# Softmax exponentials ahead of the FFN evacuations, and both FFN magnitudes at the end of the chunk

## The chip, the cores and the metric

The kernel runs on all 8 cores of one Trainium2 chip. Each core computes one batch element, with no exchange between cores. The metric is the device time in microseconds of the slowest core; lower is better.

## The reference

```python
def reference(x, Wq, Wk, Wv, betas, Wo, theta, phi, theta_noise, phi_noise):
    xn = _layernorm(x)                       # x: (8, 4096, 1024)
    return x + attn(xn, Wq, Wk, Wv, betas, Wo) + ffn(xn, theta, phi, theta_noise, phi_noise)

# attn: H=8 heads of 64, segments of L=256 rows, scanned with a memory
def step(carry, inp):
    mem, z = carry
    q_s, k_s, v_s = inp
    sq = jax.nn.elu(q_s) + 1.0
    att_mem = sq @ mem / (sq @ z)
    sk = jax.nn.elu(k_s) + 1.0
    mem = mem + jnp.einsum('bhlk,bhlv->bhkv', sk, v_s)
    z = z + sk.sum(axis=-2, keepdims=True).transpose(0, 1, 3, 2)
    att_dot = jax.nn.softmax(jnp.einsum('bhik,bhjk->bhij', q_s, k_s) * scale, axis=-1)
    att = att_dot @ v_s
    att = gate * att_mem + (1.0 - gate) * att
    return ((mem, z), att)

def ffn(x, theta, phi, theta_noise, phi_noise):
    real = jnp.einsum('bti,io->bto', x, jnp.cos(theta + theta_noise))
    imag = jnp.einsum('bti,io->bto', x, jnp.sin(phi + phi_noise))
    return jnp.sqrt(real * real + imag * imag)
```

## The kernel before

A core works through its 4096 rows in 16 chunks t of 256 rows, one segment of the attention each; a chunk has two halves u of 128 rows. All five engines run their own written-out program, in order, tied by semaphores that only count up. At the start the weights are loaded and cosine and sine of the FFN weights are made; this takes until about 177 us.

In a chunk, VectorE computes the statistics of layer norm (L496 to L502), ScalarE turns them into scales (L268 to L277), VectorE writes xn_bf (L509), TensorE transposes it (L327), VectorE copies it to xnT_sb (L517). TensorE then makes Q, K and V (L338, L349, L361), and VectorE and ScalarE the elu features. Then comes the stretch that the change touches. For each half u: TensorE makes the scores of the eight heads (L384) into banks 2 to 5; VectorE takes row maxima (L565, L570, signal s_mx); ScalarE makes eight exponentials (L293) and signals s_e1 (L297); VectorE takes reciprocals (L574) and normalises into pr_bf (L581, s_pr); TensorE transposes (L396); VectorE copies into pT_sb (L592, s_pte). The second half's scores wait for the first half's L592, since they use the same banks.

The FFN runs one chunk behind: in chunk t, between scores and transposes of half u, TensorE does the FFN matmuls of half u of chunk t-1 (L120), four groups of eight, two with cos_r and two with sin_r. They have two PSUM banks, pb[6] and pb[7], so group n waits for the evacuation of group n-2 (s_sqf). ScalarE evacuates the groups into fscr (L135, function ffn_evac); GpSimd squares both halves into stage (L237, L241) and adds them (L244, s_ss); ScalarE takes the square root as Ln and Exp, within stage (L143, L146, function ffn_mag, s_mag); VectorE adds the result to out_sb (L152, function ffn_dve, s_r2).

There is one fscr and one stage. So ffn_evac waits for s_ss of the half before, and GpSimd waits for s_r2 of the half before until it writes stage again:

```python
                    if 2 * t + u >= 1:
                        g.wait_ge(s_r2, 2 * t + u)
                    g.wait_ge(s_sqf, 8 * t + 4 * u + 2)
```

Last in a chunk, for each half: TensorE computes local attention (L412), the memory read (L434) and a transpose (L443), VectorE blends (L605 to L630), TensorE applies Wo (L454), and VectorE adds x into out_sb (L642, L645, s_r1). Then TensorE updates the memory (L464, L472) and VectorE begins the next chunk's statistics. SP issues, in order and each behind its wait, the copy of the memory (L169), the load of x for chunk t+2 (L179, behind s_r1) and the write of y for chunk t-1 (L188, behind s_r2 of its second half). After the last chunk the FFN of chunk 15 is done by itself.

Of the kernel before, what the change touches and what calls it, by code (L numbers as in the profile page):

```python
# [20 lines left out]
def build_nc(nch=16):  # L21
# [87 lines left out]
    with es:  # L109
# [18 lines left out]
        def ffn_evac(sc, tf, u):  # L128
            if tf >= 1 or u >= 1:
                sc.wait_ge(s_ss, 2 * tf + u)  # L130
            sc.drain()
            for mi in range(2):
                for half in range(2):
                    sc.wait_ge(s_ff, 8 * tf + 4 * u + 2 * mi + half + 1)
                    sc.activation(fscr[:, 1024 * mi + 512 * half:  # L135
                                       1024 * mi + 512 * half + 512],
                                  pb[6 + half][:, :],
                                  AF.Copy).then_inc(s_sqf, 1)

        def ffn_mag(sc, tf, u):  # L140
            sc.wait_ge(s_ss, 2 * tf + u + 1)
            sc.drain()
            sc.activation(stage[:, 1024:2048], stage[:, 0:1024], AF.Ln,  # L143
                          bias=cbias[:, 2:3])
            sc.drain()
            sc.activation(stage[:, 0:1024], stage[:, 1024:2048], AF.Exp,  # L146
                          scale=0.5).then_inc(s_mag, 1)

        def ffn_dve(v, tf, u):
            ppf = 2048 * (tf % 2)  # L150
            v.wait_ge(s_mag, 2 * tf + u + 1)
            v.tensor_add(out_sb[:, ppf + 1024 * u:ppf + 1024 * u + 1024],  # L152
                         out_sb[:, ppf + 1024 * u:ppf + 1024 * u + 1024],
                         stage[:, 0:1024]).then_inc(s_r2, 1)
# [92 lines left out]
        @blk.scalar  # L247
        def _(sc):
            sc.wait_ge(s_bld, 32)
            sc.activation(grow_bf[:, :], brow[:, :], AF.Sigmoid).then_inc(s_ia, 1)  # L250
            sc.drain().then_inc(s_ia, 1)
            for i in range(2):
                dst = cos_r if i == 0 else sin_r
                for p in range(NTH):
                    sc.wait_ge(s_tl, 32 * (i * NTH + p + 1))
                    if i == 0:
                        sc.wait_ge(s_ig, 1)
                        sc.activation(dst[:, 2048 * p:2048 * (p + 1)],
                                      stage[:, :], AF.Sin,
                                      bias=cbias[:, 0:1]).then_inc(s_ia, 1)  # L260
                    else:
                        sc.activation(dst[:, 2048 * p:2048 * (p + 1)],
                                      stage[:, :], AF.Sin).then_inc(s_ia, 1)
            smv3 = smv[:, :].rearrange("p (u c) -> p u c", c=2)
            for t in range(nch):
                pp = 2048 * (t % 2)
                sc.wait_ge(s_ln, t + 1)
                sc.activation(lnv[:, :], smv3[:, :, 1:2], AF.Ln, bias=cbias[:, 1:2])  # L268
                sc.drain()
                sc.activation(rstd[:, :], lnv[:, :], AF.Exp, scale=-0.5)  # L270
                sc.drain()
                sc.activation(negr[:, :], rstd[:, :], AF.Copy, scale=-1.0)
                sc.drain()
                for u in range(2):
                    sc.activation(negmr[:, u:u + 1], smv[:, 2 * u:2 * u + 1],
                                  AF.Copy, scale=negr[:, u:u + 1])
                sc.drain().then_inc(s_lnc, 1)  # L277
                sc.wait_ge(s_mq, t + 1)
                sc.activation(scr[:, 1024:2048], scr[:, 0:1024],
                              AF.Exp).then_inc(s_eq, 1)  # L280
                sc.wait_ge(s_mk, t + 1)
                sc.activation(scr[:, 3072:4096], scr[:, 2048:3072],
                              AF.Exp).then_inc(s_ek, 1)
                for u in range(2):
                    if t >= 1:
                        ffn_evac(sc, t - 1, u)
                    sc.wait_ge(s_mx, 2 * t + u + 1)
                    for h in range(8):
                        jb = 2 * (h % 2) + (h // 4)
                        ib = (h // 2) % 2  # L290
                        c = 8 * u + 2 * jb + ib
                        sl = pb[2 + jb][:, 256 * ib:256 * ib + 256]
                        sc.activation(e1_bf[:, 2048 * u + 256 * h:  # L293
                                            2048 * u + 256 * h + 256],
                                      sl, AF.Exp, bias=negms[:, c:c + 1],
                                      scale=0.125, accum_out=den[:, c:c + 1])
                    sc.drain().then_inc(s_e1, 1)  # L297
                    if t >= 1:
                        ffn_mag(sc, t - 1, u)
            for u in range(2):  # L300
                ffn_evac(sc, nch - 1, u)
                ffn_mag(sc, nch - 1, u)

        @blk.tensor
        def _(t_):
# [178 lines left out]
        def _(v):  # L484
# [7 lines left out]
            for t in range(nch):  # L492
# [69 lines left out]
                for u in range(2):  # L562
                    v.wait_ge(s_sc, 2 * t + u + 1)
                    for j in range(4):
                        v.reduce_max(negm[:, 8 * u + 2 * j:8 * u + 2 * j + 2],  # L565
                                     pb[2 + j][:, :].rearrange(
                                         "p (i c) -> p i c", c=256),
                                     axis=AX.X, negate=True)
                    v.drain()
                    v.tensor_scalar_mul(negms[:, 8 * u:8 * u + 8],  # L570
                                        negm[:, 8 * u:8 * u + 8],
                                        0.125).then_inc(s_mx, 1)
                    v.wait_ge(s_e1, 2 * t + u + 1)
                    v.reciprocal(rdb[:, 8 * u:8 * u + 8],  # L574
                                 den[:, 8 * u:8 * u + 8])
                    v.drain()
                    for h in range(8):
                        jb = 2 * (h % 2) + (h // 4)
                        ib = (h // 2) % 2
                        c = 8 * u + 2 * jb + ib  # L580
                        li = v.tensor_scalar_mul(  # L581
                            pr_bf[:, 2048 * u + 256 * h:2048 * u + 256 * h + 256],
                            e1_bf[:, 2048 * u + 256 * h:2048 * u + 256 * h + 256],
                            rdb[:, c:c + 1])
                    li.then_inc(s_pr, 1)
                    v.wait_ge(s_pt, 2 * t + u + 1)
                    for j in range(4):
                        src = pb[2 + j][:, :].rearrange(
                            "p (i kt q) -> p i kt q", i=2, kt=2)
                        dst = pT_sb[:, 2048 * u:2048 * u + 2048].rearrange(  # L590
                            "p (kt h q) -> p h kt q", kt=2, h=8)[:, 2 * j:2 * j + 2]
                        li = v.tensor_copy(dst, src)  # L592
                    li.then_inc(s_pte, 1)
                    if t >= 1:
                        ffn_dve(v, t - 1, u)
                for u in range(2):
                    bkA = pb[3] if u == 0 else pb[5]
                    bkB = pb[4] if u == 0 else pb[2]
# [39 lines left out]
                    if t >= 2 and u == 0:  # L638
# [8 lines left out]
                                 x_sb[:, pp + 1024 * u + 512:  # L647
                                      pp + 1024 * u + 1024],
                                 bh1[:, :]).then_inc(s_r1, 1)
            for u in range(2):  # L650
                ffn_dve(v, nch - 1, u)

# [24 lines left out]
```

## Time and profile before

| | |
|---|---|
| median of three runs | 1677.64 us (1675.57 to 1679.18) |
| the profiled execution | 1681.74 us, span 1679.9 us |
| spans of the cores | 1668.8 to 1679.9 us |
| mean granted TensorE clock | 0.741 to 0.749 of full speed |
| TensorE matmul busy | 779.0 us (46%) |
| VectorE busy | 676.4 us (40%) |
| ScalarE busy | 336.5 us (20%) |
| GpSimd busy | 215.9 us (13%) |

The profile is of the slowest core. PE is TensorE, DVE VectorE, ACT ScalarE, POOL GpSimd; ACTq is the sequencer of ScalarE. Busy shares say how much an engine did, the chain and the waits say what the end depended on. A row of the timeline gives start and duration in us, then engine, line, operation, output and input, how many instructions are merged, and in brackets how long the engine had idled and what released it.

### The profile page before, as it was taken

The numbers are of one execution on the slowest core, as the hardware profiler recorded it, in microseconds if no ns is written. First come the engines' busy times: TensorE is split into PE (matmuls) and PEld (weight loads), VectorE is DVE, ScalarE is ACT, GpSimd is POOL, SyncE is SP. The second block draws the span as 40 slices with busy tenths as digits, with TensorE's granted clock in tenths as the row PEclk, the third lists the DMA queues.
The fourth block names the chain that finished last, engine by engine and source line by source line (L and its number), as shares of the span: only waits on it lengthen the run. The fifth ranks groups of instructions, "written<-read, shape, count | busy, mean of one in ns | idle before, by whom it ended". The sixth has DMA issues, their size and how long they took to land.

```text
span 1679.9 us, 14643 instructions; the slowest of 8 cores (1668.8 to 1679.9 us)
## 1 busy us (share of the span) xinstructions
PE 779.0 (46%) x5061; PEld 443.7 (26%) x5125; DVE 676.4 (40%) x1409; ACT 336.5 (20%) x828; POOL 215.9 (13%) x127
## 2 busy tenths in 40 slices
PE   0000336355463645464554636454645555364544
PEld 0000214232232323232323323232323232232322
DVE  0000344443444444454434454444444444543441
ACT  0111211304031212213030312122130303121222
POOL 1101000202011111102020201111020202011112
PEclk9999957667686767677776867776766768576767
DMA  9455100010101001010101010010101010100000
GB/s 176 100 125 125 26 1 27 1 50 2 51 2 51 2 1 52 1 52 0 51 2 51 2 50 2 4 50 0 52 0 51 2 51 2 51 2 25 2 25 25
DMA packets 18121, 56.49 MB, mean 34 GB/s; under 512 B 1217, under 2 KB 5249, under 8 KB 18050
## 3 DMA queue, kind: packets, MB, share of 16 engines
q1 hardware_dynamic: 10050, 34.59, 6.4%
q0 software_dynamic: 8000, 20.97, 6.0%
q8 instruction: 42, 0.69, 0.2%
q14 instruction: 29, 0.24, 0.0%
HBM read 41.98 MB, written 16.78 MB: 35 GB/s over the span
## 4 chain that ended last, share of the span: by engine, by line
PE 45%; DVE 25%; DMA 9%; issue 7%; ACT 6%; ACTq 5%; DVEq 2%; POOLq 0%; POOL 0%
PE pb L120 16%; PE pb L454 6%; PE pb L338 5%; ACTq L297 5%; DVE pT_sb L592 4%; DVE pr_bf L581 4%; PE pb L396 4%; PE pb L361 3%; PE pb L349 3%; DMA stage<-th 3%; ACT e_bf L293 3%; DVE xnT_sb L517 2%; DVE attT_bf L630 2%; DMA stage<-thn 2%; DMA stage<-phn 2%
## 5 line engine op out<-in xcount | busy, mean ns | idle before, releaser
L237 POOL TENSOR_TENSOR stage<-fscr 128x1024 f32<-128x1024 bf16 x32 | 60.5, 1892 | 1246.8 <-ACT fscr L135 1242.9
L396 PE MATMUL pb<-ident_sb,pr_bf 128*128 128x128 bf16 x512 | 59.7, 309 | 226.3 <-DVE pr_bf L581 226.3
L120 PE MATMUL pb<-cos_r,xnT_sb 128*128 128x512 bf16 x496 | 160.4, 489 | 0.9 <-issue 0.2
L327 PE MATMUL pb<-ident_sb,xn_bf 128*128 128x128 bf16 x256 | 29.8, 309 | 275.9 <-DVE xn_bf L509 275.9
L135 ACT ACTIVATE fscr<-pb 128x512 bf16<-128x512 f32 x128 | 76.3, 597 | 347.1 <-PE pb L120 346.9
L454 PE MATMUL pb<-wo_r,attT_bf 128*128 128x512 bf16 x240 | 105.6, 618 | 77.2 <-DVE attT_bf L630 77.2
L574 DVE RECIPROCAL rdb<-den 128x8 f32<-128x8 f32 x32 | 6.5, 203 | 312.9 <-ACTq L297 312.9
L293 ACT ACTIVATE e_bf<-pb,negms 128x256 bf16<-128x256 f32 x256 | 117.0, 491 | 16.6 <-DVE negms L570 16.6
L120 PE MATMUL pb<-sin_r,xnT_sb 128*128 128x512 bf16 x496 | 116.9, 384 | 6.2 <-ACT fscr L135 5.1
L396 PEld LDWEIGHTS pb<-ident_sb,pr_bf 128*128 128x128 bf16 x512 | 52.1, 143 | 241.1 <-issue 241.1
L338 PE MATMUL pb<-xnT_sb,wq_b 128*128 128x256 bf16 x512 | 91.3, 363 | 45.3 <-DVE xnT_sb L517 45.3
L592 DVE CAST pT_sb<-pb 128x512 bf16<-128x512 f32 x128 | 79.5, 684 | 67.8 <-PE pb L396 67.8
L509 DVE TENSOR_SCALAR xn_bf<-x_sb,rstd,negmr 128x1024 bf16<-128x1024 f32 x32 | 24.6, 810 | 193.2 <-ACTq L277 193.2
L327 PEld LDWEIGHTS pb<-ident_sb,xn_bf 128*128 128x128 bf16 x256 | 26.0, 143 | 276.8 <-issue 276.8
L268 ACT ACTIVATE lnv<-smv,cbias 128x2 f32<-128x2 f32 x16 | 4.7, 296 | 437.6 <-DVE smv L502 437.6
L120 PEld LDWEIGHTS pb<-cos_r,xnT_sb 128*128 128x128 bf16 x512 | 58.8, 120 | 97.1 <-issue 70.5
L338 PEld LDWEIGHTS pb<-xnT_sb,wq_b 128*128 128x128 bf16 x512 | 65.3, 130 | 71.0 <-issue 49.1
L565 DVE TENSOR_REDUCE negm<-pb 128x2 f32<-128x512 f32 x128 | 79.5, 684 | 8.9 <-PE pb L384 8.9
L384 PE MATMUL pb<-kT_bf,qT_bf 64*128 64x256 bf16 x256 | 28.1, 352 | 111.5 <-DVE sk_bf L547 67.7
L244 POOL TENSOR_TENSOR stage<-stage 128x1024 f32<-128x1024 f32 x32 | 74.8, 2338 | 4.6
L642 DVE TENSOR_TENSOR out_sb<-x_sb,pb 128x512 f32<-128x512 f32 x32 | 22.0, 688 | 120.9 <-PE pb L454 120.9
L120 PEld LDWEIGHTS pb<-sin_r,xnT_sb 128*128 128x128 bf16 x512 | 50.6, 99 | 67.5 <-issue 10.0
(85 smaller groups left out, 1196.1 us busy)
## 6 DMA issues: line engine op xcount, KB each, us to landing
x_sb<-x SPq DMA_DIRECT2D x16, 1024.0 KB, 6.4
y<-out_sb SPq DMA_DIRECT2D x16, 1024.0 KB, 8.4
stage<-th POOLq DMA_DIRECT2D x4, 1024.0 KB, 6.2
stage<-thn POOLq DMA_DIRECT2D x4, 1024.0 KB, 9.1
stage<-ph POOLq DMA_DIRECT2D x4, 1024.0 KB, 5.4
stage<-phn POOLq DMA_DIRECT2D x4, 1024.0 KB, 8.5
wq_b<-wq POOLq DMA_DIRECT2D x1, 1024.0 KB, 16.9
wk_b<-wk POOLq DMA_DIRECT2D x1, 1024.0 KB, 22.6
```

The lines of the kernel that those rows point to most:

```text
L120: li = t_.matmul(pb[6 + half][:, :], xnT_sb[:, ppf + 256 * dt + 128 * u: ppf + 256 * dt + 128 * u + 128], w_s[:, 1024 * dt + 512 * half: 1 ...
L135: sc.activation(fscr[:, 1024 * mi + 512 * half: 1024 * mi + 512 * half + 512], pb[6 + half][:, :], AF.Copy).then_inc(s_sqf, 1)
L237: g.tensor_mul(stage[:, 0:1024], fscr[:, 0:1024], fscr[:, 0:1024])
L244: g.tensor_add(stage[:, 0:1024], stage[:, 0:1024], stage[:, 1024:2048]).then_inc(s_ss, 1)
L293: sc.activation(e1_bf[:, 2048 * u + 256 * h: 2048 * u + 256 * h + 256], sl, AF.Exp, bias=negms[:, c:c + 1], scale=0.125, accum_out=den[:, ...
L297: sc.drain().then_inc(s_e1, 1)
L338: li = t_.matmul(pb[2 + mt // 2][:, 256 * (mt % 2): 256 * (mt % 2) + 256], wq_b[:, 512 * kt + 128 * mt: 512 * kt + 128 * mt + 128], xnT_sb ...
L396: li = t_.matmul(pb[2 + h // 2][:, 256 * (h % 2) + 128 * kt: 256 * (h % 2) + 128 * kt + 128], pr_bf[:, 2048 * u + 256 * h + 128 * kt: 2048 ...
L454: li = t_.matmul((bh0 if half == 0 else bh1)[:, :], attT_bf[:, 128 * ft:128 * ft + 128], wo_r[:, 1024 * ft + 512 * half: 1024 * ft + 512 * ...
L565: v.reduce_max(negm[:, 8 * u + 2 * j:8 * u + 2 * j + 2], pb[2 + j][:, :].rearrange("p (i c) -> p i c", c=256), axis=AX.X, negate=True)
L581: li = v.tensor_scalar_mul(pr_bf[:, 2048 * u + 256 * h:2048 * u + 256 * h + 256], e1_bf[:, 2048 * u + 256 * h:2048 * u + 256 * h + 256], r ...
L592: li = v.tensor_copy(dst, src)
```

## The change

On ScalarE, in each half, the evacuations of the FFN are issued behind the softmax exponentials instead of ahead of them. The FFN magnitudes of both halves are issued in the second half, behind its evacuations, instead of one at the end of each half. On VectorE, the additions of the magnitudes, one behind each half's copy into pT_sb, are both issued at the end of the chunk, behind the last addition into out_sb. The final FFN behind the last chunk follows the same order on ScalarE. TensorE, GpSimd and SP have the same program as before.

```diff
                 for u in range(2):
-                    if t >= 1:
-                        ffn_evac(sc, t - 1, u)
                     sc.wait_ge(s_mx, 2 * t + u + 1)
                     for h in range(8):
...
                     sc.drain().then_inc(s_e1, 1)
                     if t >= 1:
-                        ffn_mag(sc, t - 1, u)
+                        ffn_evac(sc, t - 1, u)
+                        if u == 1:
+                            ffn_mag(sc, t - 1, 0)
+                            ffn_mag(sc, t - 1, 1)
             for u in range(2):
                 ffn_evac(sc, nch - 1, u)
-                ffn_mag(sc, nch - 1, u)
+            ffn_mag(sc, nch - 1, 0)
+            ffn_mag(sc, nch - 1, 1)
...
                     li.then_inc(s_pte, 1)
-                    if t >= 1:
-                        ffn_dve(v, t - 1, u)
...
                                  bh1[:, :]).then_inc(s_r1, 1)
+                if u == 1 and t >= 1:
+                    ffn_dve(v, t - 1, 0)
+                    ffn_dve(v, t - 1, 1)
             for u in range(2):
                 ffn_dve(v, nch - 1, u)
```

## Rows read from the trace of the kernel before

**Rows 1.** The page, part 4: the chain that ended last, by engine.
```profile
PE 45%; DVE 25%; DMA 9%; issue 7%; ACT 6%; ACTq 5%; DVEq 2%; POOLq 0%; POOL 0%
```
**Rows 2.** Waits: who waited for whom, total us, times, longest us.
```profile
DVE rdb L574 <- ACTq L297: 312.9, 32, 11.1
...
PE pb L396 <- DVE pr_bf L581: 226.3, 32, 9.3
```
**Rows 3.** Timeline of one chunk, from its first scores to the next chunk's.
```profile
841.57 0.62 PE L384 MATMUL pb<-kT_bf,qT_bf 64*128 64x256 bf16 x8 [4.24 <-DVE sk_bf L547]
...
842.12 5.29 PE L120 MATMUL pb<-cos_r,xnT_sb 128*128 128x512 bf16 x16
...
844.86 0.17 DVE L570 TENSOR_SCALAR negms<-negm 128x8 f32<-128x8 f32 x1
...
845.78 0.60 ACT L135 ACTIVATE fscr<-pb 128x512 bf16<-128x512 f32 x1 [5.76 <-PE pb L120]
...
847.25 3.62 PE L120 MATMUL pb<-sin_r,xnT_sb 128*128 128x512 bf16 x15
...
851.46 0.47 ACT L293 ACTIVATE e_bf<-pb,negms 128x256 bf16<-128x256 f32 x1
...
855.33 0.20 DVE L574 RECIPROCAL rdb<-den 128x8 f32<-128x8 f32 x1 [10.29 <-ACTq L297]
...
857.75 1.86 PE L396 MATMUL pb<-ident_sb,pr_bf 128*128 128x128 bf16 x16 [6.88 <-DVE pr_bf L581]
859.72 2.48 DVE L592 CAST pT_sb<-pb 128x512 bf16<-128x512 f32 x4 [2.12 <-PE pb L396]
...
862.35 1.04 PE L384 MATMUL pb<-kT_bf,qT_bf 64*128 64x256 bf16 x8 [2.74 <-DVE pT_sb L592]
...
880.56 2.48 DVE L592 CAST pT_sb<-pb 128x512 bf16<-128x512 f32 x4 [2.12 <-PE pb L396]
...
904.57 0.68 DVE L645 TENSOR_TENSOR out_sb<-x_sb,pb 128x512 f32<-128x512 f32 x1
...
933.73 0.62 PE L384 MATMUL pb<-kT_bf,qT_bf 64*128 64x256 bf16 x8 [4.24 <-DVE sk_bf L547]
```
**Rows 4.** Timeline of the same chunk: the FFN's squares, magnitude and addition.
```profile
851.77 1.89 POOL L241 TENSOR_TENSOR stage<-fscr 128x1024 f32<-128x1024 bf16 x1 [1.63 <-ACT fscr L135]
...
853.81 2.34 POOL L244 TENSOR_TENSOR stage<-stage 128x1024 f32<-128x1024 f32 x1
...
856.28 1.15 ACT L143 ACTIVATE stage<-stage,cbias 128x1024 f32<-128x1024 f32 x1 [1.08 <-POOL stage L244]
857.50 1.06 ACT L146 ACTIVATE stage<-stage 128x1024 f32<-128x1024 f32 x1
...
862.12 1.22 DVE L152 TENSOR_TENSOR out_sb<-out_sb,stage 128x1024 f32<-128x1024 f32 x1
```
**Rows 5.** Timeline of chunk 0, which has no FFN beside it.
```profile
203.60 0.89 PE L384 MATMUL pb<-kT_bf,qT_bf 64*128 64x256 bf16 x8 [4.24 <-DVE sk_bf L547]
...
207.43 0.47 ACT L293 ACTIVATE e_bf<-pb,negms 128x256 bf16<-128x256 f32 x1 [5.37 <-DVE negms L570]
...
230.33 2.48 DVE L592 CAST pT_sb<-pb 128x512 bf16<-128x512 f32 x4 [2.12 <-PE pb L396]
```
**Rows 6.** Windows of 3 us: busy us by engine, then granted clock, DMA.
```profile
851.00:854.00 3.00, 0.00 (x0) 0.00 (x0) 0.00 (x0) 3.00 (x12) 2.09 (x2) 1.00 0.00 0
854.00:857.00 3.00, 0.00 (x0) 0.00 (x0) 1.60 (x7) 1.92 (x7) 2.14 (x1) 0.79 0.00 0
...
896.00:899.00 3.00, 0.59 (x4) 0.35 (x4) 2.09 (x4) 0.00 (x0) 0.00 (x0) 0.62 0.00 0
```
**Rows 7.** Timeline of the end, by engine.
```profile
1645.32 0.68 DVE L645 TENSOR_TENSOR out_sb<-x_sb,pb 128x512 f32<-128x512 f32 x1
...
1674.37 1.23 DVE L152 TENSOR_TENSOR out_sb<-out_sb,stage 128x1024 f32<-128x1024 f32 x1 [12.63 <-ACT stage L146]
...
1661.28 1.01 PE L120 MATMUL pb<-sin_r,xnT_sb 128*128 128x512 bf16 x2 [5.11 <-ACT fscr L135]
```

## The prediction

> **What bounds the kernel now.** I read the page's chain first, then the waits, then one chunk of the timeline, then the clock. No engine is full. The chain that ended last is 45% TensorE, 25% VectorE and 6% ScalarE, with a further 5% of ScalarE's queue [rows 1]: it hops between engines all the time, and a microsecond is worth saving only if it lies on that hop. The waits show the hop that the change touches. VectorE waits 312.9 us in 32 waits for the exponentials (L297, the signal behind them), and then TensorE waits 226.3 us in 32 for the normalised probabilities (L581) [rows 2]: nearly 10 and 7 us in each half of each chunk.
>
> The timeline says why [rows 3]. I count from the first score matmul of a chunk (841.57 = 0). Score maxima are ready at 3.46 (844.86 + 0.17), but the exponentials begin only at 9.89 (851.46): ScalarE first evacuates four FFN groups, one after another as TensorE makes them. The exponentials take 3.87 to VectorE's reciprocal (855.33), and the transposes begin at 16.18 (857.75), though TensorE was idle from 9.30 (847.25 + 3.62). Their copy L592 starts at 18.15, the second half's scores at 20.78, the second half's L592 at 38.99 (880.56). The chunk's last VectorE work is L645, which ends at 63.68; the next chunk's scores start at 92.16 (933.73). Nothing of layer norm waits for anything but L645: VectorE runs in order.
>
> Chunk 0 shows the same stretch without any FFN [rows 5]: 203.60 to 230.33 is 26.73 against 38.99. So all that the FFN costs in the softmax stretch is 12.26 us a chunk. That is the most which any reordering there can win, if the clock stays as it is.
>
> **Part 1: the evacuations go behind the exponentials (ScalarE).** No instruction is added; four L135 per half move behind eight L293. Now the exponentials start about 0.1 after the maxima, at 3.6 (chunk 0: 207.43 - 203.60 = 3.83, with slower scores [rows 5]), and end at 7.5. VectorE's normalisation is done by 9.8 and is no longer what TensorE waits for. What is late next is the FFN itself: it has two banks, so its third group waits for the first evacuation. TensorE finishes the first two groups at 5.8 (5.29 for 16 matmuls from 0.55 [rows 3]) and then idles: first L135 at 7.5, 0.60 long, TensorE again at 8.2. The last two groups take 3.5 at the high clock (3.62 for 15, with the last one's flow-through [rows 3]) and end at 11.7. Transposes: 1.86 at the low clock [rows 3]; at the high one I take 1.2, an estimate from halving the stream. L592 starts at 13.0 instead of 18.15, and the second half's scores, 2.63 later, at 15.6. The second half repeats it: L592 at 28.6 instead of 38.99. **Gain with the high clock kept: 10.4 us a chunk.**
>
> The clock takes part of that back. It is binary in these rows, 1.2 or 2.4 GHz, granted 0.50 or 1.00. TensorE idle since 850.87 still has 1.00 in 851 to 854 and a mean 0.79 in 854 to 857, which puts the fall near 855.7, 4.9 us after the last matmul; but after nothing except short bursts since 893.1 it fell in 896 to 899 (mean 0.62, so near 896.7) [rows 6]. The new pauses in the FFN are 2.4 us in the first half and up to 4 in the second, where the first two groups start nearer the high clock and finish sooner while the exponentials still end 7.5 after the scores. They lie between these two cases. A fall costs what a cold start costs: 5.29 for 16 against 3.62, 1.7 us [rows 3]. No fall: gain 10.4. A fall in each half: gain 7.0. The pauses recur 30 times and the second is long, so I take two thirds of the falls: **gain 8.1 us a chunk.**
>
> The Trainium skill, "TensorE: Matmul & The Clock Gate", section on HAM oscillation, says that a loop of matmul bursts parted by waits is throttled anew in every round. By that rule the gain would be the lower one, 7.0, everywhere (rival B below); the rows above show the fall, but for longer pauses than most of these.
>
> **Part 2: both magnitudes and both adds go to the chunk's end.** This looks like a mere move of 2 x (1.15 + 1.06) on ScalarE and 2 x 1.22 on VectorE [rows 4]; before, they lay beside TensorE's work and cost nothing (L152 at 862.12 ran while the scores of the second half did). But there is one stage buffer. GpSimd waits for s_r2, VectorE's first add, before it writes the second half's squares into stage, and that add now stands behind L645 at the end of the chunk. The second magnitude waits for GpSimd, the second add for the magnitude, and queued behind the second add are the next chunk's statistics, the head of everything. ScalarE, blocked in the same wait, has nothing earlier to do. So these run one after another with TensorE idle, from the moment where L496 would have started:
> first L152 1.22, and 0.20 to GpSimd; L237 and L241, 2.04 apart each (851.77 to 853.81), 4.08; L244 2.34; 0.13 to ScalarE; L143 to L146 1.22 (856.28 to 857.50); L146 1.06; 0.10 to VectorE; second L152 1.16 until the next instruction [rows 4]. Sum 11.51: **cost 11.5 us a chunk.** TensorE's small state matmuls (L464, L472) lie under the first two of these microseconds and hide nothing more. The first magnitude was free long before: its squares are summed in the second half's exponentials.
>
> The DMAs: the y write waits for the second s_r2 on SP as before, and now starts 11 us behind the x load rather than with it; its buffer is used again a chunk later. The state copy L169 stands behind it on SP but is wanted only after the next scores. I cost both at nothing; each has tens of us of cover.
>
> **Sum.** In 14 chunks (1 to 14) the period grows by 11.5 - 8.1 = 3.4: +47.6. Chunk 15 gains 8.1 and then meets the tail. Before, the last L152 ends 30.3 after L645 starts (1645.32 to 1675.60) [rows 7]. After, worked out with the same durations: first FFN evacuation of chunk 15 not before 10.9 (ScalarE still in the old magnitude), the last two groups of that half 11.7 to 17, its sum at 22, the second half's evacuations 22 to 28.4, both magnitudes behind them, the first add at 32, then the 11.5 chain less one add: 42.4. Tail +12.2 - 8.1 = +4.1. The second pair of the last half started at 1661.28 in the row of before, behind the same kind of wait [rows 7]. Total +51.7. The profiled execution took 1681.7 (span 1679.9), 4 above the median of 1677.6, so I add the difference to both: 1733 for such an execution, 1729 against the median.
>
> **Rivals.**
> A. The clock holds through the new pauses: per chunk 11.5 - 10.4 = 1.1, 15.4, tail 1.8: 1695. For it: it stood for 4.9 us of idleness once [rows 6]. Against: the pause follows a cold start and comes twice a chunk.
> B. It falls in each pause: 11.5 - 7.0 = 4.5, 63, tail 5.2: 1746. Were both last pairs cold throughout and the transposes too, it would be 8.2 less gain, about 1815; nothing in the rows keeps TensorE cold through 16 dense matmuls.
> C. Faster: the FFN disappears entirely under the softmax, so that a chunk's stretch is chunk 0's. Gain 12.3 against 11.5 gives -0.8 in each of 14 chunks, tail -0.1: 1667. It decides once the FFN adds less than about 0.4 us per half to chunk 0's stretch (12.3 - 11.5, over two halves). Against it: 32 matmuls at the high clock are 7 us and the exponentials block for 7.5 before the second pair can start.
> D. The serial chain at the end is covered for 3.6 of its 11.5 us, by an overlap that I do not see: +3.4 - 3.6 in 14 chunks and +4.1 behind them, 1679, no change. Against: the one buffer and the in-order queue leave no room.
>
> **Chances.** Forecast 0.45, A 0.18, B 0.22, C 0.06, D 0.09. Range 1692 to 1756, which takes in A and B and leaves C and D out. A measurement here can tell 0.2% (3.4 us) from no change: faster 0.06, same 0.08, slower 0.86.
>
> **What would show it.** L293 starts about 0.1 after L570, and VectorE's wait for L297 falls from nearly 10 to about 4 us each. TensorE's L120 waits for L135, 30 times, 2.4 to 4 us. VectorE's L152 waits for L146 once a chunk, about 9 us, with GpSimd's L237 released by L152 rather than by L135. ScalarE's wait for L502 shrinks, while its wait for L244 appears at the chunk's end. The chunk period goes from 92.16 to about 95.5. I am wrong if that period is under 93, if the wait of L152 is not there, or if the FFN's last pairs keep one clock level throughout.

## The result and the profile after

The changed kernel takes 1722.46 us (median of 8 runs, 1721.26 to 1723.32) against 1676.72 for the one before in the same series: 45.7 us slower, ratio 1.0272 with a 95% interval of 1.0261 to 1.0283. The forecast was 1729, range 1692 to 1756. The profiled execution took 1728.2 us, 5.7 above that median, and has a span of 1726.4 us on its slowest core, core 2, 46.5 more than before.

The chain that ended last, from the page of the changed kernel; the counterpart is [rows 1]:

```profile
PE 35%; DVE 26%; ACT 13%; DMA 8%; issue 7%; POOL 4%; DVEq 4%; POOLq 2%; ACTq 1%
PE pb L120 9%; ACT e_bf L291 7%; PE pb L456 6%; PE pb L340 5%; DVE pT_sb L594 5%; DVE negm L567 3%; PE pb L363 3%; PE pb L351 3%; DMA stage<-th 3%; DVE xnT_sb L519 2%; POOL stage L244 2%; DVE attT_bf L630 2%; DMA stage<-thn 2%; DMA stage<-phn 2%; DVEq L503 2%
```

TensorE has gone from 45% to 35% of the chain: much of the FFN is off it. GpSimd, which was at 0%, has come onto it, with its sum L244. The waits say the same (who waited for whom, total us, times, longest); they answer to [rows 2]:

```profile
POOL stage L237 <- DVE out_sb L152: 585.1, 17, 39.1
...
DVE out_sb L152 <- ACT stage L146: 164.1, 17, 18.2
...
DVE rdb L576 <- ACTq L295: 127.5, 32, 4.4
...
PE pb L120 <- ACT fscr L135: 105.1, 32, 7.8
```

VectorE's wait for the exponentials fell from 312.9 to 127.5 us. TensorE's wait for the probabilities fell from 226.3 to 18.2 us, and in its place TensorE waits 105.1 us, 3.3 each, for evacuations. VectorE waits 164.1 us for the magnitude, and GpSimd is released 17 times by the addition L152 rather than by the evacuation.

ScalarE's wait for the statistics (L502, now L504) fell from 437.6 to 92.4 us, and it now waits 458.8 us for GpSimd's sum L244.

One chunk of the timeline, first half, second half, chunk's end and the start of the next; it answers to [rows 3, 4]:

```profile
859.93 1.05 PE L386 MATMUL pb<-kT_bf,qT_bf 64*128 64x256 bf16 x8 [4.24 <-DVE sk_bf L549]
...
863.92 0.47 ACT L291 ACTIVATE e_bf<-pb,negms 128x256 bf16<-128x256 f32 x1 [5.53 <-DVE negms L572]
...
867.93 1.08 ACT L135 ACTIVATE fscr<-pb 128x512 bf16<-128x512 f32 x2 [0.26 <-issue]
868.07 3.30 DVE L583 TENSOR_SCALAR pr_bf<-e_bf,rdb 128x256 bf16<-128x256 bf16 x8
868.67 5.30 PE L120 MATMUL pb<-sin_r,xnT_sb 128*128 128x512 bf16 x16 [3.04 <-ACT fscr L135]
869.16 1.93 POOL L237 TENSOR_TENSOR stage<-fscr 128x1024 f32<-128x1024 bf16 x1 [40.76 <-ACT fscr L135]
...
877.61 0.62 PE L386 MATMUL pb<-kT_bf,qT_bf 64*128 64x256 bf16 x8 [2.74 <-DVE pT_sb L594]
...
885.32 1.66 DVE L583 TENSOR_SCALAR pr_bf<-e_bf,rdb 128x256 bf16<-128x256 bf16 x8
885.92 5.30 PE L120 MATMUL pb<-sin_r,xnT_sb 128*128 128x512 bf16 x16 [4.13 <-ACT fscr L135]
...
892.22 2.48 DVE L594 CAST pT_sb<-pb 128x512 bf16<-128x512 f32 x4 [5.24 <-PE pb L398]
...
915.54 0.68 DVE L645 TENSOR_TENSOR out_sb<-x_sb,pb 128x512 f32<-128x512 f32 x1
916.14 1.22 DVE L152 TENSOR_TENSOR out_sb<-out_sb,stage 128x1024 f32<-128x1024 f32 x1
...
926.48 1.23 DVE L152 TENSOR_TENSOR out_sb<-out_sb,stage 128x1024 f32<-128x1024 f32 x1 [9.12 <-ACT stage L146]
927.62 0.69 DVE L498 BATCH_NORM_STATS2 stat<-x_sb 128x6 f32<-128x512 f32 x1
...
938.86 5.01 PE L340 MATMUL pb<-xnT_sb,wq_b 128*128 128x256 bf16 x32 [2.81 <-DVE xnT_sb L519]
...
955.51 1.04 PE L386 MATMUL pb<-kT_bf,qT_bf 64*128 64x256 bf16 x8 [4.24 <-DVE sk_bf L549]
```

Before, the statistics followed L645 at once:

```profile
905.16 0.69 DVE L496 BATCH_NORM_STATS2 stat<-x_sb 128x6 f32<-128x512 f32 x1
```

Counted from the first scores: the second L594 now starts at 32.29 (before 38.99), and from there L645 starts after 23.32 (before 24.01). From L645 to the first statistics it is 12.08; before, that was 0.59 (904.57 to 905.16). From the statistics to the next scores it is 27.89 against 28.57. The differences are -6.70, -0.69, +11.49 and -0.68, together +3.42: the period of this chunk went from 92.16 to 95.58. Over the 14 periods from chunk 1 to chunk 15 the mean went from 92.68 to 95.86, by the starts of L268, which is 44.5 us of the 46.5 in span. Core 2 is the slowest: on the other seven cores the mean is 95.17 to 95.54, against 92.36 to 92.72 on the eight cores before.

GpSimd and ScalarE in the same gap at the chunk's end:

```profile
917.57 1.89 POOL L237 TENSOR_TENSOR stage<-fscr 128x1024 f32<-128x1024 bf16 x1 [38.31 <-DVE out_sb L152]
919.60 1.89 POOL L241 TENSOR_TENSOR stage<-fscr 128x1024 f32<-128x1024 bf16 x1
921.63 2.34 POOL L244 TENSOR_TENSOR stage<-stage 128x1024 f32<-128x1024 f32 x1
...
925.32 1.06 ACT L146 ACTIVATE stage<-stage 128x1024 f32<-128x1024 f32 x1
```

It is one file of instructions, each released by the one ahead, while the other engines have nothing: GpSimd had been idle for 38.31 us, though its input was in fscr since the evacuations at 885 to 892.

Windows of the same core (busy us by engine, then granted clock, DMA share, GB/s) over the two pauses in the FFN; they answer to [rows 6]:

```profile
866.00:869.00 3.00, 0.33 (x2) 0.22 (x3) 1.13 (x6) 2.74 (x10) 0.00 (x0) 1.00 0.00 0
869.00:872.00 3.00, 3.00 (x11) 1.08 (x9) 2.37 (x4) 0.61 (x2) 1.93 (x1) 0.67 0.00 0
...
883.00:886.00 3.00, 0.08 (x1) 0.11 (x2) 0.88 (x5) 2.74 (x12) 0.00 (x0) 1.00 0.00 0
886.00:889.00 3.00, 3.00 (x10) 1.11 (x10) 0.98 (x6) 0.76 (x2) 0.00 (x0) 0.68 0.03 5
```

In the pause itself (865.63 to 868.67, and 881.79 to 885.92) the clock still stands at 1.00 as far as these windows show. It falls when TensorE is at work again: a mean of 0.67 in 869 to 872, with TensorE busy throughout, means one microsecond at 1.00 and two at 0.50, so the fall is near 870. The pause is paid for behind it, in the last two groups, 5.30 us each time instead of 3.6.

### The profile page after: what moved, and what is told of

It reads as the page before. It is cut to its first block, busy times and chain, and to the rows that moved or that the text cites. A ratio compares the mean times of both kernels' runs of the same rounds, so it can differ in the third digit from the quotient of the medians.

```text
span 1726.4 us, 14707 instructions; the slowest of 8 cores (1711.4 to 1726.4 us)
## 1 busy us (share of the span) xinstructions
PE 779.2 (45%) x5125; PEld 423.8 (25%) x5125; DVE 691.1 (40%) x1409; ACT 336.4 (19%) x828; POOL 216.7 (13%) x127
## 4 chain that ended last, share of the span: by engine, by line
PE 35%; DVE 26%; ACT 13%; DMA 8%; issue 7%; POOL 4%; DVEq 4%; POOLq 2%; ACTq 1%
PE pb L120 9%; ACT e_bf L291 7%; PE pb L456 6%; PE pb L340 5%; DVE pT_sb L594 5%; DVE negm L567 3%; PE pb L363 3%; PE pb L351 3%; DMA stage<-th 3%; DVE xnT_sb L519 2%; POOL stage L244 2%; DVE attT_bf L630 2%; DMA stage<-thn 2%; DMA stage<-phn 2%; DVEq L503 2%
## 5 line engine op out<-in xcount | busy, mean ns | idle before, releaser
L237 POOL TENSOR_TENSOR stage<-fscr 128x1024 f32<-128x1024 bf16 x32 | 61.3, 1915 | 1293.3 <-ACT fscr L135 708.2
L120 PE MATMUL pb<-sin_r,xnT_sb 128*128 128x512 bf16 x512 | 154.7, 470 | 105.1 <-ACT fscr L135 105.1
L291 ACT ACTIVATE e_bf<-pb,negms 128x256 bf16<-128x256 f32 x256 | 117.2, 483 | 198.0 <-DVE negms L572 198.0
L120 PE MATMUL pb<-cos_r,xnT_sb 128*128 128x512 bf16 x512 | 145.8, 449 | 0.0
L456 PE MATMUL pb<-wo_r,attT_bf 128*128 128x512 bf16 x256 | 110.2, 609 | 71.1 <-DVE attT_bf L630 71.1
L594 DVE CAST pT_sb<-pb 128x512 bf16<-128x512 f32 x128 | 79.5, 684 | 122.8 <-PE pb L398 122.8
L143 ACT ACTIVATE stage<-stage,cbias 128x1024 f32<-128x1024 f32 x32 | 36.7, 1147 | 460.2 <-POOL stage L244 458.8
L120 PEld LDWEIGHTS pb<-sin_r,xnT_sb 128*128 128x128 bf16 x512 | 57.4, 116 | 202.4 <-issue 171.6
L340 PE MATMUL pb<-xnT_sb,wq_b 128*128 128x256 bf16 x512 | 86.4, 349 | 45.3 <-DVE xnT_sb L519 45.3
L152 DVE TENSOR_TENSOR out_sb<-out_sb,stage 128x1024 f32<-128x1024 f32 x32 | 39.1, 1222 | 164.1 <-ACT stage L146 164.1
L340 PEld LDWEIGHTS pb<-xnT_sb,wq_b 128*128 128x128 bf16 x512 | 62.9, 125 | 68.3 <-issue 49.1
L583 DVE TENSOR_SCALAR pr_bf<-e_bf,rdb 128x256 bf16<-128x256 bf16 x256 | 77.7, 377 | 2.9 <-issue 0.4
L120 PEld LDWEIGHTS pb<-cos_r,xnT_sb 128*128 128x128 bf16 x512 | 55.0, 113 | 85.5 <-issue 49.1
L244 POOL TENSOR_TENSOR stage<-stage 128x1024 f32<-128x1024 f32 x32 | 74.9, 2340 | 4.6
L241 POOL TENSOR_TENSOR stage<-fscr 128x1024 f32<-128x1024 bf16 x32 | 60.5, 1892 | 56.8 <-ACT fscr L135 50.8
```

The costliest lines, as they stand in the source:

```text
L120: li = t_.matmul(pb[6 + half][:, :], xnT_sb[:, ppf + 256 * dt + 128 * u: ppf + 256 * dt + 128 * u + 128], w_s[:, 1024 * dt + 512 * half: 1 ...
L237: g.tensor_mul(stage[:, 0:1024], fscr[:, 0:1024], fscr[:, 0:1024])
L241: g.tensor_mul(stage[:, 1024:2048], fscr[:, 1024:2048], fscr[:, 1024:2048])
L244: g.tensor_add(stage[:, 0:1024], stage[:, 0:1024], stage[:, 1024:2048]).then_inc(s_ss, 1)
L291: sc.activation(e1_bf[:, 2048 * u + 256 * h: 2048 * u + 256 * h + 256], sl, AF.Exp, bias=negms[:, c:c + 1], scale=0.125, accum_out=den[:, ...
L340: li = t_.matmul(pb[2 + mt // 2][:, 256 * (mt % 2): 256 * (mt % 2) + 256], wq_b[:, 512 * kt + 128 * mt: 512 * kt + 128 * mt + 128], xnT_sb ...
```

## The experiments

### Each part alone

Part 1 alone takes the evacuations behind the exponentials and leaves the rest once per half (edit against the kernel before):

```diff
                 for u in range(2):
-                    if t >= 1:
-                        ffn_evac(sc, t - 1, u)
                     sc.wait_ge(s_mx, 2 * t + u + 1)
...
                     if t >= 1:
+                        ffn_evac(sc, t - 1, u)
                         ffn_mag(sc, t - 1, u)
```

> Only ScalarE's order of part 1: the four evacuations of each half behind its exponentials, magnitude and VectorE's addition still once per half, behind that half's copy into pT_sb. My theory (gain of part 1 is real, but at the old place the additions are now late): the evacuations end about 14.6 us after the first scores instead of 10.0, the magnitude at 21.5, VectorE waits for it some 4 us ahead of the second half's maxima, and again some 7 us ahead of the blend. Period 92.16 - 6.7 + 4 + 1.2 + 8 = about 98 us, time about 1760. Rival (part 1 simply gains its 6.7 us a chunk): period 85.5, time about 1580.

Measured: 1686.24 us, ratio 1.005 (1.0034 to 1.0066) to the kernel before. It lies between the two: neither my 1760 nor the rival's 1580. VectorE's timeline in one chunk, whose first scores start at 846.44:

```profile
866.61 1.22 DVE L152 TENSOR_TENSOR out_sb<-out_sb,stage 128x1024 f32<-128x1024 f32 x1 [4.33 <-ACT stage L146]
867.75 2.48 DVE L564 TENSOR_REDUCE negm<-pb 128x2 f32<-128x512 f32 x4
...
888.24 1.23 DVE L152 TENSOR_TENSOR out_sb<-out_sb,stage 128x1024 f32<-128x1024 f32 x1 [4.31 <-ACT stage L146]
...
889.70 0.69 DVE L607 TENSOR_TENSOR m2t<-rmb,g_tile 128x512 f32<-128x512 f32 x1
```

VectorE does wait for the magnitude, 4.3 us twice, as I said. But L607 begins at 43.26 from the first scores, where the changed kernel has it at 36.23 (896.16) and the one before at 43.46 (885.03): the waits and additions cost 7.0 us, what the exponentials had won. I had added 13.2, by counting the stalls in full; that part of each lay over waits that were there anyway (VectorE for transposes and scores, TensorE for the first evacuation) is my reading, not shown by a run. So with part 1 the additions do have to move; the question is only where to.

Part 2 alone keeps the evacuations ahead of the exponentials (edit against the changed kernel, as are those that follow):

```diff
                 for u in range(2):
+                    if t >= 1:
+                        ffn_evac(sc, t - 1, u)
                     sc.wait_ge(s_mx, 2 * t + u + 1)
...
                     if t >= 1:
-                        ffn_evac(sc, t - 1, u)
                         if u == 1:
                             ffn_mag(sc, t - 1, 0)
                             ffn_mag(sc, t - 1, 1)
```

> Only part 2: evacuations ahead of the exponentials as before, both magnitudes behind the second half's exponentials and both additions at the chunk's end. My theory: the serial chain add, square, square, sum, magnitude, add costs its 11.5 us a chunk by itself: period 103.7 (102.4 to 105.8), time 1840 to 1890. Rival (the chain is mostly hidden and the loss of the changed kernel came from part 1's pauses): period under 97, time under 1750.

Measured: 1832.02 us, ratio 1.0923 (1.0904 to 1.0943); the periods of the last twelve chunks lie between 102.39 and 102.46. My theory gave 103.7 as a sum and 1840 to 1890, and the time lies 8 us below that range; the rival is out. The chain costs 10.2 us a chunk against 92.16. Its VectorE wait shows the chain unchanged:

```profile
DVE out_sb L152 <- ACT stage L146: 164.2, 17, 18.3
```

Part 1 takes 109.6 us off this kernel (1832.0 to 1722.5): that is its gain where nothing takes it back.

### What makes the chain: the buffer or the place

A second stage buffer, orders as in the changed kernel:

```diff
+    stageb = sbt("stageb", [128, 2048], F32)
+    stg = [stage, stageb]
...
-                    if 2 * t + u >= 1:
-                        g.wait_ge(s_r2, 2 * t + u)
+                    if 2 * t + u >= 2:
+                        g.wait_ge(s_r2, 2 * t + u - 1)
# and stage -> stg[u] in ffn_mag, ffn_dve and GpSimd's three operations
```

> The changed kernel with a second stage buffer, one for each half, so that GpSimd's squares of the second half wait only for the addition two halves back; orders of all engines as in the changed kernel. My theory (the one buffer makes the chain): both additions at the end cost only 2.4 us, no wait for the magnitude: period 95.57 - 9.1 = 86.5 (85.3 to 88.7), time about 1590 (1575 to 1625). Rival (the engines' order alone costs, whatever the buffers): period stays 95.6, time 1722.

Measured: 1568.7 us, ratio 0.9357 (0.934 to 0.9374), below my range of 1575 to 1625. The periods of the last eight chunks are 85.33 to 85.45. VectorE waits for a magnitude only twice in the whole run (20.1 and 1.4 us in total) instead of 17 times, and in its timeline both additions stand one behind the other ahead of the statistics, with no wait:

```profile
849.53 1.22 DVE L154 TENSOR_TENSOR out_sb<-out_sb,stage 128x1024 f32<-128x1024 f32 x1
850.66 1.22 DVE L154 TENSOR_TENSOR out_sb<-out_sb,stageb 128x1024 f32<-128x1024 f32 x1
851.80 0.69 DVE L500 BATCH_NORM_STATS2 stat<-x_sb 128x6 f32<-128x512 f32 x1
```

With one buffer, but the additions in VectorE's waits for the Wo matmuls:

```diff
                     li.then_inc(s_bl, 1)
+                    if t >= 1:
+                        ffn_dve(v, t - 1, u)
                     v.wait_ge(s_wo, 2 * t + u + 1)
...
-                if u == 1 and t >= 1:
-                    ffn_dve(v, t - 1, 0)
-                    ffn_dve(v, t - 1, 1)
```

> The changed kernel with each half's addition issued on VectorE ahead of its wait for the Wo matmuls of the same half, one stage buffer as before. VectorE idles 3.9 us there. My theory: nothing of the additions or of the chain is left on the path, period 95.57 - 11.0 = 84.6 (83.5 to 86.5), time 1550 to 1590, and a little less than with two stage buffers. Rival (the second magnitude is not done when the second addition comes, about 10 us after the first): VectorE waits there, period 88 to 92, time 1610 to 1670.

Measured: 1573.65 us, ratio 0.9398 (0.936 to 0.9436), periods 85.16 to 85.66 from chunk 2 on. That is within the range, but the period is 0.7 above my 84.6, and the time not less but 5 us more than with two stage buffers. The timeline of that kernel shows where the chain went, engines VectorE, GpSimd, ScalarE:

```profile
832.32 1.22 DVE L152 TENSOR_TENSOR out_sb<-out_sb,stage 128x1024 f32<-128x1024 f32 x1
836.29 0.69 DVE L644 TENSOR_TENSOR out_sb<-x_sb,pb 128x512 f32<-128x512 f32 x1 [2.76 <-PE pb L456]
...
833.74 1.89 POOL L237 TENSOR_TENSOR stage<-fscr 128x1024 f32<-128x1024 bf16 x1 [22.56 <-DVE out_sb L152]
...
841.50 1.06 ACT L146 ACTIVATE stage<-stage 128x1024 f32<-128x1024 f32 x1
...
844.24 1.22 DVE L152 TENSOR_TENSOR out_sb<-out_sb,stage 128x1024 f32<-128x1024 f32 x1
```

The same chain of 10 us runs from 832 to 842.6, under the second half's blend, and the second addition at 844.24 finds it done. It is not quite free there: L608 of the second half takes 1.67 instead of 0.69 beside GpSimd (the last section has the rows) and lies on the chain that ended last. The order of waits has not changed, nor the one buffer; the first addition has. To see that by itself, only the first addition was moved, to behind the first half's L645:

```diff
-                if u == 1 and t >= 1:
-                    ffn_dve(v, t - 1, 0)
-                    ffn_dve(v, t - 1, 1)
+                    if t >= 1:
+                        ffn_dve(v, t - 1, u)
```

> The changed kernel with the first half's addition on VectorE behind the first half's L645 instead of behind the second's; nothing else moved, one stage buffer, both additions still on VectorE's path. My theory (only the order of the first addition against GpSimd's wait for s_r2 makes the serial chain; the two additions by themselves cost 2.4 us): period about 86.5, and settling makes it 85.33 to 86.6, time 1570 to 1590. Rival (the chain ends on the path wherever the first addition stands in the last third of the chunk): 90 or more, over 1635.

Measured: 1577.31 us, ratio 0.9404 (0.9388 to 0.9419), periods 85.4 to 89.0 on the slowest core. One addition, 1.22 us long, issued behind the first half's L645 rather than the second's is worth 145 us.

### What the pauses cost: the clock

The changed kernel with TensorE kept busy in each pause. The eight matmuls write partitions of a bank that nothing reads:

```diff
                 for half in range(2):
                     n = 8 * tf + 4 * u + 2 * mi + half
+                    if mi == 1 and half == 0 and tf < nch - 1:
+                        for _i in range(8):
+                            t_.matmul(pb[1][64:128, :],
+                                      xnT_sb[:, ppf:ppf + 64],
+                                      w_s[:, 0:512], start=True, stop=True,
+                                      skip_group_check=True)
```

> The changed kernel with eight more matmuls of 64 rows by 512 columns in each half, ahead of the third FFN group, into unused partitions of a bank, results used by nothing: about 1.7 us of work in the 3 to 4 us in which TensorE otherwise waits for the first evacuation. My theory (the pause costs the clock, 5.3 instead of 3.6 us for the last two groups in each half): the groups take 3.6, the softmax stretch is up to 3.4 us a chunk shorter, period 92.16, time about 1675. Rival (what is lost there is waiting and not clock, or the extra matmuls delay the group): no gain, 1722 or more.

Measured: 1689.02 us, ratio 1.0071 (1.0053 to 1.0089) to the kernel before: 33.4 us less than the changed kernel, with 240 matmuls more. One chunk of TensorE:

```profile
946.32 1.91 PE L119 MATMUL pb<-sin_r,xnT_sb 128*64 128x512 bf16 x8
949.43 3.61 PE L126 MATMUL pb<-sin_r,xnT_sb 128*128 128x512 bf16 x16 [1.20 <-ACT fscr L141]
...
962.47 1.91 PE L119 MATMUL pb<-sin_r,xnT_sb 128*64 128x512 bf16 x8
965.00 3.61 PE L126 MATMUL pb<-sin_r,xnT_sb 128*128 128x512 bf16 x16 [0.61 <-ACT fscr L141]
```

Both last pairs take 3.61 instead of 5.30, and the first starts 8.74 after the first scores, as it does without the extra matmuls, so what it gains is the clock and not waiting. On this core, the slowest, eight of the fourteen periods are 92.13 to 92.17, as the theory has it. The five ahead of them are 94.3 to 95.6 and the last is 95.61; so the time is 14 us above the 1675 that I expected.

The same matmuls in the kernel with the additions in the Wo waits:

> The kernel with the additions in the waits for the Wo matmuls (1573.65 us, period 85.33) and the same eight matmuls in each half. My theory: both last pairs keep the high clock, up to 3.4 us a chunk less: period 81.9 to 83, time about 1525 to 1545. Rival: the period stays at 85.33, since that value already had one pair per chunk warm or settles again, time 1574.

Measured: 1560.35 us, ratio 0.9312 (0.9294 to 0.933). It gained 13 us; on the slowest core, whose span is 9 us above the next, most periods stayed near 85.3 and three fell to about 81.95, on core 0 seven did. Neither expectation was met as written: both values occur.

### Do durations add up, or does a chunk settle?

Several kernels with different sums gave the same period to a few hundredths. So the changed kernel was given a little more work on its path:

```diff
+                for _i in range(N):          # N = 1, N = 4
+                    v.drain()
+                    li = v.tensor_copy(m2t[:, :], pb[5][:, :])
                 li.then_inc(s_xne, 1)
```

> The changed kernel with one VectorE copy of 128x512 from PSUM (0.69 us) and a drain more in each chunk, behind the copies into xnT_sb and ahead of their signal, so that Q, K and V start about 0.8 us later. It writes a scratch tile, nothing else. My theory (the periods 92.16, 95.57, 102.40 and twice 85.33 seen so far are values at which a chunk settles, since TensorE that starts later stays cold for less): the settled period stays 95.57 and the time within 3 us of the changed kernel's. Rival (a sum of durations, as in the prediction): 95.57 + 0.8 = 96.4 and 1722 + 12 = 1734.

> The same with four copies and drains, about 3.1 us. My theory of settling: the next value up, 95.57 + 3.41 = 98.99, in most chunks, time 1722 + 48 = 1770. Rival (sum of durations): 95.57 + 3.1 = 98.7, time 1767; the two differ in whether the periods repeat to a few hundredths.

With one copy: 1727.53 us, ratio 1.0305 (1.029 to 1.0319). Its TensorE rows (the chunk starts at 952.97):

```profile
936.14 5.20 PE L340 MATMUL pb<-xnT_sb,wq_b 128*128 128x256 bf16 x32 [3.57 <-DVE m2t L523]
...
961.72 3.61 PE L120 MATMUL pb<-sin_r,xnT_sb 128*128 128x512 bf16 x16 [2.95 <-ACT fscr L135]
...
977.29 5.08 PE L120 MATMUL pb<-sin_r,xnT_sb 128*128 128x512 bf16 x16 [2.46 <-ACT fscr L135]
```

TensorE waits 3.57 for the copies, where it was 2.81: the 0.76 us are there. But the last ten periods are 95.55 to 95.65, the same as without. The first half's last pair now keeps the high clock (3.61 instead of 5.30 after nearly the same pause, 2.95 against 3.04), while the second half's loses it after a shorter one, 2.46. So the length of the pause alone does not say whether the clock falls; in the changed kernel itself a pause of 2.13 (at 484.19) was followed by 5.30 and one of 2.98 (at 598.91) by 3.61. The time rose by 5 us and not by 12: my "within 3" was too tight, the sum further off.

With four copies: 1765.87 us, ratio 1.0536 (1.0521 to 1.0551). Here the sum was right (1767) and the settling wrong: the periods wander between 97.4 and 99.0 (in the last five 97.73, 97.41, 98.42, 98.96, 97.74), with a mean of 98.3. So a chunk settles in some kernels and not in others. In this one the mean is within 0.4 us of what the durations say (98.7); the next kernel shows that this is no rule.

The last two put the best pieces together, first without and then with the extra matmuls (the edits are those above, and one drain more on VectorE behind the last chunk):

> Two stage buffers and the additions in the Wo waits together; each alone gave 85.33 in its settled chunks. Rival 1 (sum of durations: the additions' 2.4 us leave the path as well): period 83.0, time about 1537. Theory of settling: 85.33 again, time 1565 to 1575.

Measured: 1548.43 us, ratio 0.9237 (0.9224 to 0.9251). Eleven of fourteen periods are 83.5 to 83.8, three near 85.5, a mean of 84.0. On most cores three values come in turn, 83.48, 83.63 and 85.48, so what repeats can also be a group of three chunks. The sum (83.0, 1537) and the settling (85.33, 1565 to 1575) both miss; the time lies nearer to the sum, and the mean period is 1.0 above it.

> The same with eight extra matmuls in each FFN pause. Theory: 81.9 in most chunks, time 1525 to 1560, the fastest so far. Rival: like the kernel with one buffer and the same extra matmuls, 1560, since the second buffer removes no wait that is on the path there.

Measured: 1533.62 us, ratio 0.915 (0.9137 to 0.9164), within the 1525 to 1560 of the theory and the fastest kernel here: 144 us under the kernel before in its series and 189 under the changed one. Its periods go 81.4, 83.7, 84.1 in turn, not 81.9.

## Why the prediction was right, and where its terms were off

**The bound and the hop.** Right. VectorE's wait for the exponentials was on the path; ahead of it the evacuations stood. Behind the exponentials the FFN's third group waits for the first evacuation, as was said, by 3.3 us on average. L291 begins 0.1 us after the maxima are ready, and the wait is 4.0 each where "about 4" was said.

**Part 2, cost 11.5 us a chunk.** Right as a mechanism and in size: +11.49 between L645 and the statistics, the addition's wait 9.12 where about 9 was said. That one buffer together with the place of the first addition makes it is shown from both sides: a second buffer removes it, an earlier first addition removes it, and part 2 alone has it (with 102.4 where the sum said 103.7).

**Part 1, gain 8.1 us a chunk.** The total is right and its make-up is not: two errors nearly cancel. I let the clock fall in two thirds of the pauses, 20 of 30. Over the whole run it fell in 22 of the 30 on this core (19 to 26 on the eight), but not evenly: from chunk 6 to chunk 13, the chunk shown among them, in both halves. There the stretch to the second L594 gained 6.70, close to the bound of 7.0 that I gave for a fall in each half. Second, I had let the rest of the chunk stay as it was, and it gained 1.37: 0.69 up to L645 and 0.68 between the statistics and the scores, because other bursts of TensorE met the high clock sooner (L340 takes 5.01 where 5.69 was, the first L414 0.64 where 1.06 was). With 8.07 in all, the sum of 3.4 a chunk came out, but not by its own terms, and that is luck. The kernel with one copy more says the same: 0.76 us more on the path left the period where it was, so the settled period is not set by a sum of durations to that accuracy. What rows 6 could not show is that the clock can fall after the pause, with TensorE already at work.

**The skill's rule.** The Trainium skill, "TensorE: Matmul & The Clock Gate", section on HAM oscillation, has bursts parted by waits throttled anew in each round; the waits in its example are about 3 to 5 us. In the chunk shown the trace agrees (two falls, 5.30 each, behind 3.04 and 4.13). The kernel with one copy more does not everywhere: its first pair ran in 3.61 after a pause of 2.95 and its second in 5.08 after 2.46. The rule says what to fear, not in which round.

**The tail.** From L645 of chunk 15 to the end of the last addition: 41.9 us (1680.15 to 1722.06) against 30.3 before, +11.6 where +12.2 was said (42.4 less 30.3 is 12.1).

**The sum.** +51.7 forecast, +45.7 measured between the medians, +46.5 between the two spans. Of the latter, 14 periods gave 44.5 instead of 47.6: the settled ones grew by 3.4 as forecast, but the mean over all grew by 3.2, since chunks ahead of the settled stretch differ in both kernels. Chunk 15 up to its L645 gained 8.6 and the tail lost 11.6, 3.0 instead of 4.1, and chunk 1 began 1.1 us earlier.

**The rivals.** A: the clock does not hold; what it would have been worth was shown by the kernel kept warm, 1689 where A said 1695. B had the right gain in the stretch of the settled chunks but missed the 1.4 us elsewhere. C is out: the stretch is 32.29 and not chunk 0's 26.73. D is out: the chain costs 11.49, so nothing covers it.

Left open: why the kernel with one copy settles at the period of the one without and the kernel with four does not settle. That the clock takes up the difference is seen in its rows; a rule that tells the settled period ahead was not tested. What the rows do show is that the settled periods, 81.92, 85.33, 92.16, 95.57 and 102.40, stand 3.41 us or a multiple of it apart. The forecast of 3.4 for the growth fell on that step.

## What to carry to other kernels

When an operation is put off, list who waits for its signal, on every engine: with one buffer and in-order queues, a deferred consumer also defers the next producer, and two adds put side by side turned into a serial chain over three engines. Here it was enough to issue the first of them earlier, or to give it a buffer of its own; placing both in a wait that the engine had anyway did as well. And where TensorE sets the pace in bursts, price a reordering by the clock as well: pauses of 2.1 to 4.1 us cost 1.5 to 1.7 us in the work behind them in some rounds and nothing in others, and filler matmuls in them took 33, 13 and 15 us off the three kernels that got them.

## What the runs showed of the hardware

- The granted clock fell while TensorE was working, near 870, 1.4 us after the end of a pause of 3.04 us during which it had stood at 1.00. Pauses of 2.13, 2.46 and 3.04 us were followed by a fall, others of 2.95 and 2.98 us were not.
- Chunks repeated to a few hundredths of a microsecond over stretches of eight and more, at 85.33, 92.16, 95.57 and 102.40, and 0.76 us of extra work on the path left the period at 95.57.
- Some instructions of VectorE don't end while one of GpSimd runs. The eight L583 of the chunk shown take 3.30 us together in the first half and 1.66 in the second. In the first half seven take 0.28 each and one, begun 0.09 us after GpSimd's L237, takes 1.92:

```profile
869.25 1.92 DVE L583 TENSOR_SCALAR pr_bf<-e_bf,rdb 128x256 bf16<-128x256 bf16 x1
```

  It ends 0.08 us after L237 does (869.16 + 1.93), and so it is in all 15 chunks with an FFN beside them. It is not on the path there, since TensorE's last pair runs until 873.97. In the kernel with the additions in the Wo waits, the second of these two rows begins 1.2 us after GpSimd's L244 and ends 0.55 after it, again in all 15 chunks:

```profile
828.07 0.69 DVE L608 TENSOR_TENSOR m2t<-rmb,g_tile 128x512 f32<-128x512 f32 x1
...
839.03 1.67 DVE L608 TENSOR_TENSOR m2t<-rmb,g_tile 128x512 f32<-128x512 f32 x1
```

  L644, which reads one input from PSUM, takes its usual 0.69 beside GpSimd's L241 (836.29, shown above). The Trainium skill, "GPSIMD Engine Reference", section Specifications, says that the two engines share SBUF interfaces, with contention for VectorE instructions in a two-port mode or with two SBUF inputs. The second case fits L608, which reads two SBUF tensors; these rows agree. No run takes this wait away by itself, so what it costs in time is not shown.
